# Attention steps regrouped from two heads by 512 queries to four heads by 256 queries, with quarter-array matmuls for values and sums, and two late row tiles instead of four

## The edit

A step is now four heads by 256 queries. The 64 value columns of a head are taken as two halves of 32, and the ones for the sums are 32 columns, so that each of four heads has one 32-column quarter of the array; the sums of a head are then computed once for 32 output rows and read by both halves. Queries, scores, masks and the order of rows in Wo follow. The output projection starts at step 4 instead of 8 and does 14 tiles; two are left for after the loop.

```diff
+def units_of(k):
+    ring = [[(2 * k, 0, 2)], [(2 * k - 2, 0, 1), (2 * k + 3, 1, 1)], [(2 * k - 1, 0, 2)],
+            [(2 * k + 2, 0, 2)], [(2 * k + 1, 0, 2)]]
+    kept = [[b for b in blocks if 0 <= b[0] < NT] for blocks in ring]
+    return [blocks for blocks in kept if blocks]
...
-    return n // 2 if n >= 0 and n % 2 == 0 and n // 2 < 12 else None
+    return n // 2 if n >= 0 and n % 2 == 0 and n // 2 < 14 else None
...
-    mid, end = tile_at(i, 8), tile_at(i, 7)
-    return (mid if mid is not None and mid % 4 == 0 else None,
-            end if end is not None and end % 4 != 0 else None)
+    mid, end = tile_at(i, 4), tile_at(i, 3)
+    return (mid if mid is not None and mid % 2 == 0 else None,
+            end if end is not None and end % 2 != 0 else None)
...
-        return t % 2 if t < 10 else (t - 8) % 4
+        return t % 2 if t < 14 else t - 12
...
-                x_rows(t + 2 if t < 8 else t + 4)
+                x_rows(t + 2)
...
-            for tj, b0, nb, qt0 in unit_blocks(c, u):
+            for tj, q0, nq in units_of(k)[u]:
                 for s in range(2):
...
+                    m = e.matmul(bc(sp[b][:, o:o + 1], [[256, 2], [1, 128 * nq]]),
+                                 KB[64 * s:64 * (s + 1), kt:kt + 128],
+                                 bc(QP[c][64 * s:64 * (s + 1), q:q + 1], [[512, 2], [1, 128 * nq]]),
+                                 start=True, stop=True)
...
-                for s in range(2):
-                    v = 512 * tj + 256 * (p // 4) + 192 * s
-                    e.matmul(pv_b[0][64 * s:64 * (s + 1), q], VB[:, v:v + 64],
-                             ES[:, o + 512 * s:o + 512 * s + 128 * nb], start=(u == 0), stop=False)
-                for s in range(2):
-                    e.matmul(pv_b[1][64 * s:64 * (s + 1), q], CB[:, B_ONES:B_ONES + 64],
-                             ES[:, o + 512 * s:o + 512 * s + 128 * nb], start=(u == 0), stop=False)
+                for half in range(2):
+                    for h in range(4):
+                        v = 512 * tj + 256 * (j // 2) + 192 * (h % 2) + 32 * half
+                        w = o + 512 * (h % 2) + 256 * (h // 2)
+                        q = 256 * half + 128 * q0
+                        e.matmul(pv_b[0][32 * h:32 * (h + 1), q:q + 128 * nq], VB[:, v:v + 32],
+                                 ES[:, w:w + 128 * nq], start=(u == 0 and half == 0), stop=False)
+                for h in range(4):
+                    w = o + 512 * (h % 2) + 256 * (h // 2)
+                    q = 128 * q0
+                    e.matmul(pv_b[1][32 * h:32 * (h + 1), q:q + 128 * nq], CB[:, B_ONES:B_ONES + 32],
+                             ES[:, w:w + 128 * nq], start=(u == 0), stop=False)
...
-            for b in range(2):
-                for s in range(2):
-                    v = 64 * (2 * p + s)
-                    m = e.matmul(pv_b[b][64 * s:64 * (s + 1), 0:512], VGZ[64 * b:64 * (b + 1), v:v + 64],
-                                 EGM[64 * b:64 * (b + 1), o:o + 512], start=False, stop=True)
+            for b, half in ((0, 0), (1, 0), (0, 1)):
+                v = 256 * j + 128 * half
+                m = e.matmul(pv_b[b][:, 256 * half:256 * (half + 1)], VGZ[64 * b:64 * (b + 1), v:v + 128],
+                             EGM[64 * b:64 * (b + 1), o:o + 256], start=False, stop=(b == 1 or half == 1))
...
-            e.activation(LR[i % 2][:], pv_b[1][:], AF.Ln).then_inc(s_ln, 1)
+            inv = LR[i % 2][:, 0:256]
+            e.activation(inv, pv_b[1][:, 0:256], AF.Ln).then_inc(s_ln, 1)
             e.wait_ge(s_ln, i + 1)
-            e.activation(LR[i % 2][:], LR[i % 2][:], AF.Exp, scale=-1.0).then_inc(s_rz, 1)
+            e.activation(inv, inv, AF.Exp, scale=-1.0).then_inc(s_rz, 1)
...
-        late_project(12, 0, NC - 1)
+        late_project(14, 0, 0, NC - 2)
+        late_project(14, 1, 0, NC - 2)
         e.wait_ge(s_div, 32)
-        late_project(12, NC - 1, NC)
-        late_project(13, 0, NC)
-        late_transposes(11)
-        e.wait_ge(s_x1p, 2)
-        late_project(14, 0, NC)
-        late_transposes(12)
-        late_gate(11)
-        e.wait_ge(s_x1p, 4)
-        late_project(15, 0, NC)
+        late_project(14, 0, NC - 2, NC)
+        late_project(14, 1, NC - 2, NC)
+        late_project(15, 0, 0, NC)
         late_transposes(13)
-        late_gate(12)
+        late_project(15, 1, 0, NC)
+        late_gate(13)
         late_transposes(14)
-        late_gate(13)
+        late_gate(14)
         late_transposes(15)
-        late_gate(14)
         late_gate(15)
```

More of the change, by code:

```diff
@@ new lines, in unit_range, with masked_blocks, masks_before @@
+def unit_range(k, u):
+    bl = units_of(k)[u]
+    return bl[0][1], bl[-1][1] + bl[-1][2]
+def masked_blocks(k, u):
+    out = []
+    for tj, q0, n in units_of(k)[u]:
+        for q in range(q0, q0 + n):
+            if abs(2 * k + q - tj) == 2:
+                out.append((q, B_MASKR if 2 * k + q > tj else B_MASKL))
+    return out
+UNITS = [len(units_of(i // 4)) for i in range(NSTEP)]
+FIRST_UNIT = [sum(UNITS[:i]) for i in range(NSTEP + 1)]
+def masks_before(i, u):
+    return sum(bool(masked_blocks(a // 4, b)) for a in range(i + 1) for b in range(UNITS[a]) if (a, b) < (i, u))
@@ L123, in _check_geometry, with bank_uses @@
+def bank_uses(i, b):
+    return (FIRST_UNIT[i] + 1 - b) // 2
 def _check_geometry():
     got = set()
[L125 to L135, removed]
+    for k in range(8):
+        for u in range(len(units_of(k))):
+            masked = dict(masked_blocks(k, u))
+            for tj, q0, n in units_of(k)[u]:
+                for q in range(q0, q0 + n):
+                    assert (tj, 2 * k + q) not in got
+                    got.add((tj, 2 * k + q))
+                    want = {-2: B_MASKL, 2: B_MASKR}.get(2 * k + q - tj)
+                    assert masked.get(q) == want, (k, u, tj, q)
@@ L453, in bc, with at_tiles @@
         return bass.AP(v.tensor, v.offset, [v.ap[0]] + dims)
[L455 to L460, removed]
+    def at_tiles(i):
+        o = 2048 * (i // 4) + 256 * (i % 4)
+        return bc(AT[:, o:o + 1], [[128, 2], [1024, 2], [1, 128]])
     def first_rows(t):
@@ L521, in sync_program @@
                 e.wait_ge(s_wr[b], turn + 1)
-                x_rows(t + 2 if t < 8 else t + 4)
-            if t == 7:
+                x_rows(t + 2)
+            if t == 9:
                 for b in range(2):
[L526 to L531, removed]
+                    e.wait_ge(s_sf[b], bank_uses(24, b))
+                x_rows(14)
+                x_rows(15)
+            if t == 13:
+                for b in range(2):
+                    e.wait_ge(s_sf[b], bank_uses(NSTEP, b))
                 e.wait_ge(s_pv, NSTEP)
@@ L608, in gpsimd_program @@
         for i in range(NSTEP):
-            if i == 8:
+            if i == 4:
                 e.wait_ge(s_bo, 16)
[L611 to L616, removed]
+            for u in range(UNITS[i]):
+                n = FIRST_UNIT[i] + u
+                blocks = masked_blocks(i // 4, u)
+                if not blocks:
+                    continue
+                q0, mask = blocks[0]
+                base = 5120 * (i % 2) + 1024 * u + 128 * q0
+                dims, mdims = [[256, 4], [1, 128]], [[0, 4], [1, 128]]
+                if len(blocks) == 2:
+                    dims, mdims = [[256, 4], [128, 2], [1, 128]], [[0, 4], [128, 2], [1, 128]]
+                v = bc(ES[:, base:base + 1], dims)
                 e.wait_ge(s_sr[n % 2], n // 2 + 1)
-                e.tensor_tensor(v, v, m, ALU.mult).then_inc(s_mask, 1)
-                if u == 1 and i >= 8 and i % 2 == 0:
-                    add_bo((i - 8) // 2)
+                e.tensor_tensor(v, v, bc(CB[:, mask:mask + 1], mdims), ALU.mult).then_inc(s_mask, 1)
+                if u == 1 and i >= 4 and i % 2 == 0:
+                    add_bo((i - 4) // 2)
             if i in (2, 5, 8, 11, 14, 21):
@@ L630, in gpsimd_program @@
                 expert_load(1)
-        add_bo(12)
-        for t in range(13, NT):
+        for t in range(14, NT):
             add_bo(t)
@@ L757, in scores @@
         def scores(i, u):
[L758 to L759 removed]
+            c, k, j = i // 8, i // 4, i % 4
+            n = FIRST_UNIT[i] + u
             b = n % 2
@@ L763, in scores @@
             if u == 0:
-                query_ready(c, p)
-                if p == 0 and c < 3:
-                    e.wait_ge(s_k, 2 * min(c + 2, 4))
-            for tj, b0, nb, qt0 in unit_blocks(c, u):
+                query_ready(c, 2 * j + 1)
+                if j == 0:
+                    e.wait_ge(s_k, 2 * min((2 * k + 3) // 4 + 1, 4))
+            for tj, q0, nq in units_of(k)[u]:
                 for s in range(2):
[L769 to L773, removed]
+                    o = 512 * s + 128 * q0
+                    q = 1024 * j + 256 * (k % 2) + 128 * q0
+                    kt = 2048 * (j // 2) + 128 * tj
+                    m = e.matmul(bc(sp[b][:, o:o + 1], [[256, 2], [1, 128 * nq]]),
```

(120 more changed lines are left out.)

100 lines of the change are left out of this document (31 added, 69 removed).

## The computation

```python
# x: (8, 2048, 1024); 16 query heads of 64, 4 key/value heads; each key/value head serves 4 query heads
q, k = rope((x @ Wq + bq) as heads), rope((x @ Wk + bk) as heads)
v = (x @ Wv + bv) as heads
mask = |i - j| <= 256  or  i is one of 4 global positions  or  j is one
probs = softmax(q @ k.T / 8 + (0 where mask else -inf))
x1 = layernorm(x + (probs @ v) @ Wo + bo)
logits = x1 @ gate_w.T                 # 8 experts
w, sel = top_k(logits, 2); w = softmax(w)
y = sum over the 2 chosen experts of w * (x1 @ expert_w[e].T)
out = layernorm(x1 + y)
```

## Baseline

| what | before |
|---|---|
| time, median of 3 (lowest to highest) | 529.08 us (528.0 to 529.27) |
| profiled execution: its time, its span | 528.26 us, 526.5 us |
| PE, DVE, ACT, POOL busy over the span | 88%, 62%, 54%, 52% |
| 80 to 132 us (first steps): PE, ACT busy | 51.19 and 46.27 of 52 us |
| 132 to 265 us (steps that also project): PE, ACT busy | 130.74 and 97.42 of 133 us |
| 265 to 304 us (last steps): PE, ACT busy | 39.00 and 32.82 of 39 us |
| 304 to 321 us (late tiles): PE, DVE busy; DMA share | 16.59 and 12.99 of 17 us; 0.97 |
| ScalarE exp of 1024 columns, mean | 1017 ns |
| ScalarE Ln and Exp of 512 columns of sums, mean | 603 and 630 ns |
| GpSimd mask of 256 and of 512 columns, mean | 734 and 1156 ns |
| EW<-ewb, 6 loads of 2048 KB, issued | 304.7 to 352.7 us, 18.8 us to landing |

### One profiled run, no edit

One profiled execution on the slowest core, in us unless ns is written; L12 is line 12 of the kernel. 1 busy time (PEld: TensorE's weight loads), 2 busy tenths in 40 slices (PEclk: granted clock), 3 DMA queues, 4 the chain that ended last, 5 costly groups with the idle time before them and its releaser, 6 DMA issues.

```text
span 526.5 us, 11289 instructions; the slowest of 8 cores (523.1 to 526.5 us)
## 1 busy us (share of the span) xinstructions
PE 463.9 (88%) x4333; PEld 244.7 (46%) x4333; DVE 324.2 (62%) x667; ACT 282.7 (54%) x396; POOL 276.2 (52%) x298
## 2 busy tenths in 40 slices
PE   0999989999999999999999995459999999999930
PEld 0756744444445445444444453425555555555510
DVE  8487766665766676667654578721211766766784
ACT  0134249998676777667789844002222354454463
POOL 8203017668687777776788890042224545544330
PEclk9999899999999999999999998559999999999985
DMA  8999923999989797629977189958457699989773
GB/s 146 175 191 193 180 98 33 110 112 109 135 124 140 120 160 128 140 37 133 206 127 165 61 266 330 299 173 270 123 144 216 193 262 279 270 258 280 218 244 120
DMA packets 27051, 91.69 MB, mean 174 GB/s; under 512 B 3376, under 2 KB 3764, under 8 KB 26104
## 3 DMA queue, kind: packets, MB, share of 16 engines
q0 software_dynamic: 12304, 44.87, 51.3%
q1 hardware_dynamic: 12968, 39.81, 23.6%
q10 hardware_dynamic: 1728, 6.29, 3.7%
HBM read 94.38 MB, written 35.39 MB: 246 GB/s over the span
## 4 chain that ended last, share of the span: by engine, by line
PE 76%; ACT 9%; DVE 6%; DMA 6%; POOL 1%; issue 1%; POOLq 0%
PE mp L1053 26%; PE wb L736 18%; ACT ES L1074 8%; PE sp L772 7%; PE pv L786 5%; PE pv L789 4%; DMA XB<-xfm 3%; PE mp_t L1036 3%; PE mp L959 3%; PE wb L743 2%; PE wb L699 2%; PE wt L832 1%; DMA ys<-YB 1%; PE mp_g L1025 1%; DMA YP<-ys,RI 1%
## 5 line engine op out<-in xcount | busy, mean ns | idle before, releaser
L618 POOL TENSOR_TENSOR ES<-ES,CB 128x256 bf16<-128x256 bf16 (+1 forms) x160 | 140.3, 888 | 110.0 <-ACT ES L1074 109.1
L1074 ACT ACTIVATE ES<-sp 128x1024 bf16<-128x1024 f32 (+2 forms) x160 | 145.9, 954 | 46.0 <-PE sp L772 45.4
L1053 PE MATMUL mp<-EW,XGT 128*128 x624 | 143.2, 384 | 0.0
L1184 ACT CAST YB<-mp 128x1024 bf16<-128x1024 f32 x39 | 39.5, 1012 | 111.9 <-PE mp L1053 107.4
L1053 PEld LDWEIGHTS mp<-EW,XGT 128*128 128x128 bf16 x624 | 60.1, 99 | 66.6 <-issue 3.4
L645 POOL DMA_INDIRECT XG<-x1s,RI x39 | 37.1, 952 | 85.4 <-PE mp_t L1036 51.3
L1672 DVE COPY XGT<-mp_t 128x1024 bf16<-128x1024 bf16 x39 | 27.0, 692 | 78.7 <-PE mp_t L1036 78.0
L786 PE MATMUL pv<-ES,VB 128*64 128x512 bf16 (+2 forms) x448 | 64.6, 314 | 0.0
L789 PE MATMUL pv<-ES,CB 128*64 128x512 bf16 (+2 forms) x448 | 61.8, 307 | 0.0
L772 PE MATMUL sp<-QP,KB 64*128 64x512 bf16 (+2 forms) x448 | 53.7, 310 | 3.1 <-ACT ES L1074 2.7
L736 PE MATMUL wb<-XB,WQ 128*64 128x512 bf16 x384 | 45.7, 380 | 0.0
(11 more groups left out here) (198 smaller groups left out, 622.2 us busy)
## 6 DMA issues: line engine op xcount, KB each, us to landing
ewb<-ewt POOLq DMA_DIRECT2D x6, 2048.0 KB, 25.6
EW<-ewb SPq DMA_DIRECT2D x6, 2048.0 KB, 18.8
ys<-YB SPq DMA_DIRECT2D x39, 256.0 KB
XR<-xstd SPq DMA_DIRECT2D x16, 512.0 KB, 9.3
out<-ZA ACTq DMA_DIRECT2D x12, 512.0 KB, 4.5
XB<-xfm POOLq DMA_DIRECT2D x8, 512.0 KB, 22.7
x1s<-AT SPq DMA_DIRECT2D x16, 256.0 KB, 11.4
EW<-ewt POOLq DMA_DIRECT2D x2, 2048.0 KB, 20.2
```

What stands on the lines that cost most here:

```text
L618: e.tensor_tensor(v, v, m, ALU.mult).then_inc(s_mask, 1)
L1053: i = e.matmul(mp[a % 2][:, 512 * half:512 * (half + 1)], XGT[a % 2][:, 128 * ci:128 * (ci + 1)], EW[:, DynSlice(v + (1024 * ci + 512 * ha ...
L1074: e.activation(dst, src, AF.Exp, scale=0.125).then_inc(s_sr[n % 2], 1)
L1184: e.copy(YB[a % 2][:], mp[a % 2][:]).then_inc(s_yr, 1)
```

## Timing with the edit

The kernel now needs 1.1% more time.

The changed kernel took 533.62 us (median of 4 runs, 531.87 to 539.41) where the kernel before took 529.00 us (median of 4). The ratio is 1.0109, with a 95% interval of 1.0077 to 1.0141: slower, beyond its uncertainty, though by less than 2%. The profiled execution took 532.68 us, its slowest core 530.9 us.

A forecast was written before the change was run, and what follows sets the result against it. TensorE was taken to bound the attention loop, busy 97 to 100% of it, and late tiles after it. Quarters 12 us, less 1 for moved projection, plus 7 from late tiles, gave 18 us: 511 us, between 503 and 521.

The forecast's parts named there:

- The moved projection: Attention loop, steps 4 to 7: they now carry 7 us of projection into a stretch with little slack, costing about 1 us.
- The quarters: Attention loop, values and sums: three array passes instead of four, about 18 us of TensorE over 32 steps, 12 us landing.
- a small product in the start of the kernel: Evidence that quarter matmuls overlap four deep: 64 of 128 columns ran in 1.07 us, 17 ns each.
- the stretch in which two exps of a step follow one another: Each loop step's chain: 1.95 us that stays; the two units of values behind it shrink for nothing.
- The end: After the loop: four late tiles took 7.01, 3.45 and 3.47 us; two of them leave the chain, saving 7 us.
- the Ln and Exp of the sums: ScalarE in the loop: half the columns, about 0.35 us less per step, so ScalarE doesn't become the bound.
- strongest way to slower: Small matmuls at 35 ns, late GpSimd mask, steps 0.6 us longer, late expert weights: 537 us; chance of slower 0.07.

## Looking back

### Why the prediction was wrong

The forecast was 511 us, a gain of 18: 12 us from quarter-array matmuls, less 1 us for 7 us of projection moved into the loop, and 7 us from two tiles fewer behind it. It left a chance of 0.10 for no gain. The measured time is 533.62 us against 529.00. The main cause is that the attention loop, which was to be 11 us shorter, became 6.9 us longer: moving two row tiles into it costs 9.9 us there, the quarters give 3.0 us back, and what the shorter end gives, 3.6 us on the slowest core, does not cover that. Stalls of TensorE for its own instructions then add 2.8 us to the loop of that core. Of the slowest core's span this is 6.9 + 2.8 - 3.6 = 6.1 us; a start 0.6 us later and a rest 2.3 us shorter than on the slowest core before make it the 4.4 us by which that span grew. The two terms of the loop missed by as much, 8.9 and 9.0 us, the end by 3.4 us, and the stalls were no term at all.

**The moved projection, put at 1 us, cost 9.9 us.** This step turned the gain into a loss, and the page before refutes it: TensorE was busy 51.2 of 52 us in those first steps, so there was no slack for 7 us of projection, nor for the 1.8 us of transposes and gates that come with it and had no term in the sum. With the quarters kept and four late tiles again, the loop was 222.7 us without its stalls; with the move it is 232.6 us. 8.8 us of that are moved work (four halves of a projection of 1.73 us, two sets of transposes of 0.57 and two gates of 0.35), and 1.4 us is one wait for VectorE. Work moved from an end that TensorE bounds into a loop that TensorE bounds gains nothing.

**The quarters, put at 12 us, gave 3.0 us: the matmul time saved was overstated, and most of what was saved became a wait.** Quarter matmuls do overlap four deep, as forecast from a small product in the start of the kernel. But values and sums of a middle step took 2.10 us where they took 2.44 (forecast: 1.7 for 2.2), since each first group after matmuls of another shape takes 0.33 us where the next one takes 0.22. Without its waits the loop with quarters and four late tiles had 9.8 us less of TensorE than before (223.0 to 213.2), not 18. Of that 3.0 us landed; 6.6 us became waits of scores for the exps of ScalarE, 2.7 before and 9.3 with quarters, and 0.2 us a wait for VectorE. The forecast knew that the stretch in which two exps of a step follow one another, 1.95 us, stays as long as it is, and set 6 us aside for it. What it missed is that the saving was only little larger than what this stretch takes. Two kernels show the mechanism: with value matmuls left out behind the exps the loop was 0.5 us shorter and the waits rose from 9.2 to 14.0 us; with as much left out in other units it was 5.4 us shorter and the waits stayed.

**The end, put at 7 us, gave 3.6 us on the slowest core.** The late tiles did take 7 us instead of 14, and the first gather of rows for the experts was ready 9.1 to 9.5 us earlier. But 8 MB of expert weights are loaded from the end of the loop on, and the last store of x1 now followed the first of these loads by 11.6 us instead of 20.8. It took 21.2 us to land, and the first gather behind it 6.9 us instead of 3.2 to 3.9, with the DMA engines busy 0.91 of its flight instead of 0.45. On the two cores that came first the stretch from the last step to the first expert was 37.8 and 39.4 us, where the eight cores had 46.1 to 46.8 before; on the other six it was 41.1 to 42.6 us. With two of the loads put behind the store the chain went through the gather alone, 6.7 to 8.8 us, and the stretch was still 39.8 to 41.9 us. So the order is not the cause. That the two late tiles which were taken away had been covering a transfer fits both, but no run with fewer bytes shows it.

**ScalarE** lost its time about as forecast: the Ln and Exp of the sums went from 603 and 630 to 388 and 417 ns, 0.43 us a step. The forecast said 0.35, where the rows it was estimated from (603 ns for 512 columns, 1017 for 1024) give 0.41. ScalarE had 11 to 27% of the loop to spare, not 10 to 25%, and did not become the bound outside of the two exps. The stretch from the first expert matmul on kept its time, 172.1 to 174.5 us against 173.5 to 176.1.

**Instruction stalls.** The forecast's strongest way to slower was 537 us: small matmuls that issue at 35 ns instead of 27, a late mask on GpSimd, and expert weights that land late. The measured time is near to it by luck, since none of the three happened. Eight quarter matmuls of 256 columns took 0.22 us, 27 ns each; TensorE never waited for GpSimd in the loop, nor for expert weights behind it. But TensorE stopped now and then for up to 3.5 us with no wait in the profile, 0.2 to 4.5 us a core, where the kernel before shows no such stop in its loop. With the kernel before merely cut to 1472 more matmuls over the same columns, these stops were 2.4 to 9.8 us a core and the kernel took 542.59 us, 2.6% more. In the changed kernel with five of six conversions of expert weights left out, and so with less for the DMA engines to move, they fell to 0.8 us at most and every loop took 232.2 to 232.9 us. Each of the 53 stops in the loops of the changed kernel and of the one cut short ends 0.9 to 1.6 us after a packet of instructions has ended. So they come where many instructions have to be brought through DMA engines that are full. They explain why the quarters on the old schedule, with a loop that is 3.0 us shorter without them, were still 0.6% slower (1.0063, interval 1.0039 to 1.0087): the slowest core there had 6.5 us of them. They do not explain the result alone: nearly without them, in one run, the change still took 532.9 us against 529.26.

A stop can cost more than its idle time, since the clock may fall behind it. On two cores of the changed kernel the granted clock fell to 0.50 once in the loop, behind a stop of 3.51 us on one and a wait of 1.42 us for VectorE on the other. Without their "issue" idle their loops took 234.1 and 234.4 us, those of the other six 232.5 to 233.2 us.

What stays open is a part of some 0.9 to 2.3 us a core of the growth in the kernel with cut matmuls, which neither idle time nor the clock shows, and whether fewer bytes behind the loop would give the whole 8.4 us (46.2 to 37.8) or more at the end.

### What to carry to other kernels

Before you count a saving, find in the chain the stretches that another engine sets, and take out of the sum all that lies in them; here a stretch of two exps, 1.95 us a step, ate two thirds of it (6.6 of 9.8 us). Work moved from one place where an engine is full to another is no gain, and the place it leaves may have been covering a transfer: look at what is loaded there. Count instructions as traffic: here, where the DMA engines were full, many short matmuls made TensorE wait for its own program, by 0.2 to 4.5 us a core in the changed kernel, and the slowest core pays.

### What the runs showed of the hardware

TensorE's instructions come over a DMA queue, and they can be late. The kernel before moved 37 packets, 0.61 MB, on it, the changed one 46, 0.75 MB, with 1152 matmuls more; with 1472 more it was 49, 0.80 MB. The timeline of core 2 of the changed kernel (start, us, engine, line, what, idle before it) shows the longest stop:

```profile
194.11 1.26 PE L728 MATMUL wb<-WO,AT 128*64 128x512 bf16 x8 [3.51 <-issue]
```

An instruction packet was in flight there from 191.70 to 192.92 us. Between 188 and 200 us the queue of the weight conversions took 90.5% of the DMA engines' time there. The Trainium skill, page "Runtime: NRT & Kernel Launch", section "Instruction fetch mechanics", says that an engine's instructions are refilled in blocks of 16 KiB over a DMA queue that its sequencer drives, and that the cost of crossing a block is mostly hidden. The first half agrees with the packets here (0.75 MB over 46 is 16.3 KB each). The second holds for the kernel before, with no stop in its loop, and not for the changed one and the one cut short: up to 4.5 and 9.8 us of a loop.

The clock fell behind this stop. On the same core, where TensorE went on at 194.11 us, the rows (window, us, busy time and number of instructions of TensorE, its weight loads, VectorE, ScalarE and GpSimd, granted clock, share of the DMA engines, GB/s) show the granted clock at 0.50 (1.2 GHz) from 194.8 to 198.2 us and at 1.00 after that:

```profile
194.80:198.20 3.40, 3.40 (x20) 1.78 (x16) 0.69 (x1) 0.00 (x0) 1.11 (x1) 0.50 0.97 129
198.20:201.60 3.40, 3.38 (x84) 1.68 (x82) 2.87 (x6) 2.14 (x3) 1.12 (x1) 1.00 1.00 140
```

The timeline of TensorE there:

```profile
195.10 3.47 PE L728 MATMUL wb<-XB,WQ 128*64 128x512 bf16 x16
```

Sixteen such matmuls took 1.89 us elsewhere (at 210.21 us on core 0), so this fall cost some 1.6 us beside the 3.51 us of the stop. In the kernel with cut matmuls it happened once on each of six cores, at stops of 1.80 to 2.62 us; core 6 there had stops of up to 2.39 us and no such fall in its loop.

VectorE slowed down where it started behind a long mask of GpSimd. The normalisation of a row tile, the same instruction in both kernels, has a minimum, median and maximum before (core 4, ns) of

```profile
L1462 DVE TENSOR_SCALAR AT<-XP,RL x13: 802/804/1437, 140.8 to 324.6; 128x1024 bf16<-128x1024 f32 x13
```

and after (core 3)

```profile
L1455 DVE TENSOR_SCALAR AT<-XP,RL x15: 803/807/2583, 114.1 to 321.5; 128x1024 bf16<-128x1024 f32 x15
```

A slow one on VectorE and a mask of 1024 columns on GpSimd, side by side on core 3 of the changed kernel. These masks take 2158 ns each on average; the second row joins one of them with one of 512 columns:

```profile
280.80 2.53 DVE L1455 TENSOR_SCALAR AT<-XP,RL 128x1024 bf16<-128x1024 f32 x1
```

```profile
280.65 3.68 POOL L611 TENSOR_TENSOR ES<-ES,CB 128x1024 bf16<-128x1024 bf16 x2 [1.11 <-ACT ES L1066]
```

The mean of that instruction in the loop went from 807 to 1562 ns. Five of the 13 in the loop took 2527 to 2583 ns, and each of the five started 0.09 to 0.15 us after such a mask and ended 0.54 to 0.56 us after it. At 114.12 us VectorE started 0.11 us ahead of one: it took 803 ns, and the mask 2680 instead of some 2120. The Trainium skill, page "SBUF — State Buffer", section "Who interferes with whom", says that a VectorE instruction in a two-port mode and a GpSimd instruction exclude each other for their whole length; the trace agrees with it, since the one that starts second is the one that is late. No run here took the masks away.
